# Packing the low and high weights of a convolution's 64-row output block into one stationary tile

### Which function is being tuned?

```python
h = _layernorm(x) * (1 + ca) + sa
# _L1_attn_ref, R = 320 channels, two sequences of 512
h = silu(einsum('bld,rd->blr', h, w1) + b1)
hc = conv_general_dilated(h.transpose(0, 2, 1), conv_w, window_strides=(1,),
                          padding=[(3, 3)], rhs_dilation=(2,))        # 4 taps, 320 -> 320
hc = hc + conv_b[None, :, None]
h = _rg_lru(hc.transpose(0, 2, 1), wa, ba, wx, bx, lam)
x = x + ga * (einsum('blr,dr->bld', h, w2) + b2)
```

### Which lines change?

For the 64-row output block (m == 2) the stationary tile is 128 columns wide: 64 columns of low weights and 64 of high weights, side by side. The tile of the three weight parts is laid out anew so that they are adjacent. One set of 10 matmuls on the high data gives low-by-high in PSUM rows 0 to 63 and high-by-high in rows 64 to 127; another 10 add high-by-low into rows 0 to 63. The two halves are added afterwards: ScalarE copies rows 64 to 127 to SBUF (`conv_part`), VectorE adds rows 0 to 63, the bias and that copy into `hc`, ScalarE rounds `hc` to `hch`, and VectorE takes the low part. Preparing the weights is split into two instructions on each of the two engines.

```diff
-        convw, convl = [tiles(v[:, 0:o], len(CONV_K)) for v in conv_mem]
-        convh = tiles(conv_mem[1][:, o:2 * o], len(CONV_K))
+        convw, convl = [tiles(v[:, 0:2 * o], len(CONV_K))[:, :, 0:R] for v in conv_mem]
+        conv_pair, convh = [tiles(conv_mem[1][:, 0:2 * o], len(CONV_K))[:, :, n:n + 2 * w] for n, w in ((2 * P, 64), (R + 64, P))]
...
+        conv_part = onehot_s[0:64, :, :].rearrange("p a b -> p (a b)").bitcast(F32)
...
+            def conv_packed(b):
+
+                last = len(CONV_K) - 1
+                pe.wait_ge(conv_low, 1)
+                for k, (i, o) in enumerate(CONV_K):
+                    pe.wait_ge(h1_ready, RT * b + i + 1)
+                    pe.matmul(bank[6][:, :], conv_pair[:, k, :], h1h[i][:, o:o + S], start=(k == 0), stop=(k == last),
+                              skip_group_check=True)
+                pe.wait_ge(h1_low, RT * (b + 1))
+                for k, (i, o) in enumerate(CONV_K):
+                    mm = pe.matmul(bank[6][0:64, :], conv_pair[:, k, 64:P], h1l[i][:, o:o + S], start=False, stop=(k == last),
+                                   skip_group_check=True)
+                mm.then_inc(conv_done, 1)
...
+                    if m == 2:
+                        conv_packed(b)
+                        continue
...
+            def conv_weights_high():
+
+                act.wait_ge(conv_in, 16 * len(CONV_K) // 2)
+                for h, cols in ((convh, slice(0, 2 * P)), (conv_pair[:, :, 64:P], slice(2 * P, R))):
+                    ins = act.activation(h, convw[:, :, cols], ACT.Copy)
+                ins.then_inc(conv_high, 1)
+
             weight_high(w1h, w1w, (w1_in, 16), w1_high)
-            shared_silu(1, lambda: weight_high(convh, convw, (conv_in, 16 * len(CONV_K) // 2), conv_high))
+            shared_silu(1, conv_weights_high)
...
                     act.wait_ge(conv_done, RT * b + m + 1)
+                    if m == 2:
+                        act.activation(conv_part, bank[6][64:P, :], ACT.Copy).then_inc(conv_part_ready, 1)
+                        act.wait_ge(hc_whole, RT * (b + 1))
+                        act.activation(hch[0:n, m, :], hc[0:n, m, :], ACT.Copy).then_inc(hc_high, 1)
+                        continue
...
             def conv_low_part(b):
                 for m in range(RT):
                     n = R_ROWS[m]
+                    if m == 2:
+                        dve.wait_ge(conv_part_ready, b + 1)
+                        stt(hc[0:n, m, :], bank[6][0:n, :], par[0:n, P_CB + m:P_CB + m + 1], conv_part, ALU.add, ALU.add)\
+                            .then_inc(hc_whole, 1)
+                        dve.wait_ge(hc_high, RT * (b + 1))
                     dve.wait_ge(hc_whole, RT * b + m + 1)
...
-            weight_low(convl, convw, convh, (conv_high, 1), conv_low)
+            dve.wait_ge(conv_high, 1)
+            for h, cols in ((convh, slice(0, 2 * P)), (conv_pair[:, :, 64:P], slice(2 * P, R))):
+                ins = low_part(convl[:, :, cols], convw[:, :, cols], h)
+            ins.then_inc(conv_low, 1)
```

More of the change, by code:

```diff
@@ L343, in two_layers @@
             "mhalf_ready", "sp_ready", "pads_ready", "ix_ready", "a2min_ready")]
+        conv_part_ready = sem("conv_part_ready")
         hT_whole, h1_whole, hc_whole = sem("hT_whole"), sem("h1_whole"), sem("hc_whole")
```

### What does the profiler show before the change?

How to read it: one execution, slowest core, us unless ns; L and a number is a source line. 1 busy time by engine, 2 the same in 40 slices (tenths; PEclk the granted TensorE clock), 3 DMA queues, 4 the chain that set the end, 5 groups by cost and what they waited for, 6 DMA issues and landing times. The chain is left out here.

```text
span 523.3 us, 6555 instructions
## 1 busy us (share of the span) xinstructions
PE 412.8 (79%) x1819; PEld 296.1 (57%) x1820; DVE 324.4 (62%) x725; ACT 174.1 (33%) x310; POOL 154.1 (29%) x201
## 2 busy tenths in 40 slices
PE   3992402688599999999997796199499799799995
PEld 0340302455367777777775425167378667589785
DVE  3599999789434444444442664875755986855541
ACT  2232210133222222222221324072379339622330
POOL 0076400100254444444440277877000000000000
PEclk9997555769789999999998899589699899799999
DMA  8696720099433333333353297223500000000101
GB/s 287 188 404 167 182 74 3 37 343 395 141 91 111 100 107 104 110 100 108 103 173 129 59 334 265 71 81 100 172 20 1 2 0 0 1 0 1 41 1 40
DMA packets 27161, 60.78 MB, mean 116 GB/s; under 512 B 3969, under 2 KB 18305, under 8 KB 26149
## 3 DMA queue, kind: packets, MB, share of 16 engines
q1 hardware_dynamic: 22100, 46.77, 26.0%
q0 software_dynamic: 5040, 13.77, 9.0%
HBM read 46.87 MB, written 13.66 MB: 116 GB/s over the span
## 5 line engine op out<-in xcount | busy, mean ns | idle before, releaser
L641 PE MATMUL bank<-arena,tile_mem 128*128 x224 | 78.3, 474 | 0.0
L1163 POOL DMA_INDIRECT tile_mem<-h_dram,tile_idx x57 | 55.6, 976 | 45.0 <-POOL tile_idx L1160 45.0
L1499 DVE TENSOR_TENSOR tile_mem<-tile_mem,bank 128x176 f32<-128x176 f32 x56 | 18.9, 337 | 70.3 <-ACT tile_mem L962 70.3
L657 PE MATMUL bank<-arena,tile_mem 88*128 x224 | 58.3, 382 | 3.4 <-DVE tile_mem L1494 3.4
L1192 POOL DMA_INDIRECT arena<-y_dram,pidx x48 | 50.5, 1053 | 34.5 <-DMA y_dram<-tile_mem 20.3
L657 PEld LDWEIGHTS bank<-arena,tile_mem 88*128 88x128 f32 x224 | 42.8, 192 | 19.1 <-issue 6.4
L740 PE MATMUL bank<-x_r,f_r 128*128 128x512 f32 x192 | 47.7, 409 | 4.3 <-DVE arena L1674 3.3
L1121 POOL TENSOR_TENSOR rstd<-ve,mhalf 128x4 f32<-128x4 f32 x8 | 8.1, 1018 | 144.4 <-DVE ve L1267 144.4
L641 PEld LDWEIGHTS bank<-arena,tile_mem 128*128 128x128 f32 x224 | 39.5, 197 | 12.6 <-issue 1.2
L740 PEld LDWEIGHTS bank<-x_r,f_r 128*128 128x128 f32 x192 | 37.3, 197 | 13.6 <-DVE arena L1674 3.7
L526 PE MATMUL bank<-arena,hT 128*128 128x256 f32 x32 | 13.2, 599 | 38.9 <-DVE hT L1345 38.9
(11 more groups left out here) (236 smaller groups left out, 752.8 us busy)
## 6 DMA issues: line engine op xcount, KB each, us to landing
y_dram<-tile_mem SPq DMA_DIRECT2D x56, 128.0 KB, 1.7
arena<-w_gu SPq DMA_DIRECT2D x3, 2112.0 KB, 13.0
arena<-w_dn SPq DMA_DIRECT2D x4, 1408.0 KB
arena<-w_gu SPq DMA_DIRECT2D x2, 2464.0 KB, 15.4
y_dram<-con SPq DMA_DIRECT2D x6, 512.0 KB, 6.8
arena<-w_f SPq DMA_DIRECT2D x6, 512.0 KB, 5.7
arena<-w_conv SPq DMA_DIRECT2D x5, 320.0 KB, 5.3
arena<-wmod SPq DMA_DIRECT2D x3, 512.0 KB, 8.1
```

Of the source, the lines that this page charges most:

```text
L641: mm = pe.matmul(bank[2 + r % 2][:, 0:2 * M], xgT[r % 2][:, k * P:(k + 1) * P], gu[:, bass.ds(e[k], 2 * M)], start=(k == 0), stop=(k == CT ...
L657: mm = pe.matmul(bank[6 + r % 2][:, 0:C], hidT[r % 2][:, k * P:(k + 1) * P], dn[:, bass.ds(e[2 + k], C)], start=(k == 0), stop=(k == 1))
L1163: pool.indirect_dma_start(out=xg[r], out_offset=None, in_=h2_dram, in_offset=bass.IndirectOffsetOnAxis(ap=tile_idx[r][:, :], axis=0))\
L1499: tt(hid[r % 2], sil[r % 2], bank[2 + r % 2][:, M:2 * M], ALU.mult).then_inc(hid_ready, 1)
```

### What were the times without the change?

| | before |
|---|---|
| time, three runs | 527.05 us median (525.68 to 529.99) |
| profiled execution | 525.12 us, span 523.3 us |
| PE busy | 412.8 us (79%) |
| DVE busy | 324.4 us (62%) |
| ACT busy | 174.1 us (33%) |
| POOL busy | 154.1 us (29%) |
| granted PE clock, 376 to 380 us | 0.50 |
| granted PE clock, 381 to 382 us | 1.00 |
| granted PE clock, 412 to 418 us, after three gaps of 1.52, 0.67 and 0.73 us | 0.76 |
| granted PE clock, 418 to 434 us | 1.00 |
| ScalarE, 382.59 to 404.56 us | no idle time in the timeline |

### Faster or slower?

New time over old: 1.0087, so slower.

The changed kernel takes 530.58 us (median of 17 runs, 528.49 to 532.37), the kernel before 525.68 us (median of 17 runs, 523.52 to 529.99). The ratio is 1.0087, with a 95% interval of 1.0068 to 1.0107: the change costs about 4.6 us by this ratio (0.87%), and the two medians lie 4.9 us apart. The profiled execution took 528.89 us, with a span of 527.1 us and a mean granted clock of 0.884.

What follows compares the result with a forecast made beforehand. The prediction took VectorE's dates and ScalarE's chain behind the handshake as the path, not TensorE's matmuls. Delays of 4.3 + 0.9 + 0.85 + 0.4, about 6.4 us, led to 533.5 us, range 530.0 to 537.0.

Steps and rivals of the forecast that it cites:

- The ten matmuls saved per sequence lie off the path: Third block, both sequences: TensorE is relieved of 2.3 us twice, with no gain, as it then waits for VectorE.
- ScalarE's wait for VectorE's add in sequence 0: Before the next hidden product's input: ScalarE is free near 380.6 us instead of 376.24, a delay of 4.3 us.
- The add and the rounding in front of the last low part: Sequence 1, third block: they take 1.4 us, of which TensorE, busy with the pass before, feels 0.85 us.
- The pause in front of the hidden product: After sequence 0's hand-over: TensorE's clock stays low for some four matmuls more, costing about 0.9 us.
- A fall of the clock behind the wait in sequence 1: Gates of sequence 1: a longer gap may lower the clock for a few matmuls, about 0.4 us on average.
- The sum, 6.4 us: Whole kernel: 4.3 + 0.9 + 0.85 + 0.4, about 6.4 us slower.
- The two clock terms: Lower TensorE clock at the hidden product, 0.9 us, and behind the longer gap in sequence 1, 0.4 us.
- The time, 533.5 us: Whole kernel after the change: 533.5 us, range 530.0 to 537.0.
- The likeliest class, slower by over 1%: Whole kernel: slower by over 1% had chance 0.70, within 1% 0.27, faster by over 1% 0.03.
- the two terms that rows carried: ScalarE's delay of 4.3 us in sequence 0 and the 0.85 us TensorE feels in sequence 1.

### Why was the prediction right on the cause and too high in size?

**The main cause.** The change makes ScalarE wait in program order for VectorE, which comes to the third block (the one of 64 rows) late. In sequence 0 ScalarE stood idle for 12.41 us, and with its rounding behind that it began the next hidden product's input 4.30 us later than it could have, on the path; in sequence 1 the same hand-over delayed the gates' fourth pass by 0.9 us. With this hand-over alone added to the kernel before, 30 matmuls kept, the kernel took 530.19 us against 525.60 (ratio 1.0084, 1.0057 to 1.0112), within the noise as much as with the whole change (1.0087, 1.0068 to 1.0107). With ScalarE's rounding in sequence 0 moved behind that input, and everything else of the change kept, it took 526.66 us (1.0019, 1.0000 to 1.0037). The Trainium skill ("Trainium Architecture — The Big Picture", section "What this means for kernel authors") says that engines run independently unless a semaphore ties them; here the trace shows what one such tie costs where the partner is 12 us behind.

Point by point:

- *The ten matmuls saved per sequence lie off the path, in front of waits for VectorE.* Held in the main. In sequence 0 TensorE's wait for the norm grew from 6.57 to 8.23 us as its block got shorter. With the packed block and no hand-over the kernel took 524.09 and 524.73 us in two runs of the comparison (ratios 0.9976 and 0.9980), a gain of 0.8 to 1.5 us where 4.6 us of matmuls were saved, and the second interval reaches to 1.0001. With ten more matmuls per sequence left out it was no faster but 2.4 us slower (527.13 us against 524.73 beside it).
- *ScalarE's wait for VectorE's add in sequence 0 delays the next hidden product by 4.3 us.* Right: 4.30 us at the hidden product and 4.17 us at ScalarE's silu behind it. An engine's place in its own order was read from VectorE's timeline (379.24 us for its low part of the block), and two known durations were added to it.
- *The add and the rounding in front of the last low part delay the gates in sequence 1 by 0.85 us.* Right: the fourth pass started 3.86 us later where the low part of the blocks before had come 3.00 us later, so 0.86 us.
- *The pause in front of the hidden product keeps TensorE's clock low for some four matmuls more, 0.9 us.* This step failed. The first six matmuls took 3.08 us (3.26 before), the next six 1.86 (1.81 before), the last six 1.55: -0.13 us in place of +0.9 by the time ScalarE could go on. Though TensorE had stood idle between the transposes and the product, the granted clock was back at 1.00 about 3.5 us after the product's start in both traces (0.92 for 384 to 385 us after; 0.62 for 380 to 381 before). The pause has no clear effect in the other traces either: in five profiles without it the clock came back 3.5 to 4.3 us after the product's start, and in the two with it 3.5 us (the changed kernel) and 4.8 us (the hand-over alone, where the time from the product's start to ScalarE's silu grew by 0.43 us). So the term was nothing or half its size, and what sets the moment was not found.
- *A fall of the clock behind the wait in sequence 1, 0.4 us.* It did not occur: the two waits of 0.91 and 0.71 us left the clock at 1.00. Where a still shorter block made the wait 3.31 us, the clock fell to 0.50 for 3.4 us behind it, and 1.8 us were lost. The Trainium skill ("TensorE: Matmul & The Clock Gate", section "HAM oscillation — how this bites in real kernels") describes waits between bursts of matmuls after which the next burst runs at the lower clock. The trace with the wait of 3.31 us agrees, except that there the next burst ran at full clock for its first 1.9 us.
- *The sum, 6.4 us.* Measured were 4.6 us by the ratio. The two clock terms (1.3 us) are the part that was mis-sized. In the traces 4.30 and 0.86 us add up to 5.2; that the whole comes to 4.6 is due to the 0.13 us of the hidden product and to 0.35 us by which VectorE starts earlier behind ScalarE's square roots (0.10 us after their end, 0.46 in the kernel before), with smaller differences behind it. The 0.10 stands in every other profile and the 0.46 only in the one profile of the kernel before; whether that is the kernel or the execution stays open.
- *The time, 533.5 us.* It was counted from the three-run median of 527.05 us; over 17 runs the kernel before takes 525.68. That and the clock terms put the forecast 2.9 us high, though the measured 530.58 lies in the range, 0.6 us above its lower end. The likeliest class, slower by over 1%, was given 0.70 and missed: the ratio is 1.0087. With 4.3 and 0.85 us alone, the two terms that rows carried, the prediction would have given about 1%.

**What stays open.** Whether the packed block by itself is worth 0.2%. In its two profiles, as in the one with the hand-over alone and the one with ten matmuls, twelve FFN matmuls behind a wait of 3.3 us took 4.3 to 4.5 us, and the clock was at 0.50 for 3.4 us around them. In the profiles of the kernel before, of the changed kernel and of the one with the rounding moved they took 5.5 us, and the clock was at 0.50 for 6.8 us. That is 1.1 us, about the gain in question. But the kernel with the hand-over alone saves no matmul, so the difference is the moment at which the clock comes back. One profile per kernel, two of one, doesn't tell whether a kernel or an execution sets that.

### What carries over to other kernels?

Before one engine's step is split so that it needs a partner's result in the middle, look up where the partner stands in its own order at that moment; the price is the partner's date less the date at which the first engine's next useful instruction could start (here VectorE's add at 378.30 less 375.42 for ScalarE's next input, 2.9 us), plus the partner's step and the second half (1.4 us). If work must be handed over and back, put the second half behind that next instruction: here one moved activation gave back 3.6 of 4.6 us. Matmuls saved in front of a wait mostly lengthen the wait, and here one that had grown to 3.31 us cost the clock behind it.

### What did the runs show of the hardware?

- A matmul of 512 columns costs TensorE the same with 128 and with 64 stationary columns: 394 ns in the records for both, and about 0.23 us from one to the next. The weight loads differ, 188 ns for 128 columns and 134 ns for 64, and are hidden behind the matmuls. The Trainium skill ("TensorE: Matmul & The Clock Gate", section "LDWEIGHTS (loading the stationary operand)") has the load's time grow with the columns, P / 1.2 ns for P of them, by which 64 more cost 53 ns (an estimate from that formula); the rows show 54, on top of some 80 ns that both records hold beyond it.
- Leaving out ten more matmuls per sequence made the kernel slower (ratio 1.0036 against 0.9980 beside it). The trace shows 1.8 of these 2.4 us behind one wait: a wait of 3.31 us was followed by a clock of 0.50 for 3.4 us, while waits of 0.91 and 0.71 us in the changed kernel left it at 1.00. In front of the twelve FFN matmuls all seven profiles have a wait of 3.26 to 3.28 us, and in all seven the clock fell to 0.50, in six during the wait and in one 1.4 us behind it.
- Three short waits with one small matmul between each (1.15, 0.67 and 0.72 us in the changed kernel, 1.52, 0.67 and 0.73 us before) were also followed by the half clock, for 6.8 us in the changed kernel and 3.4 us in the kernel before. That cost nothing, since VectorE's Hadamard adds ended later: TensorE still waited for VectorE behind it, 0.91 us and 0.29 us.
